# LSTM encoder and decoder in one kernel: gates and cells of both recurrences in PSUM, one bank per stream and gate kind, and one common value for f's two waits

## The chip, the cores and the metric

One core of one Trainium2 chip runs the whole program. The metric is the device time of one execution in microseconds (us). The engines are called PE (TensorE, with PEld for its weight loads), DVE (VectorE), ACT (ScalarE), POOL (GpSimd) and SP (SyncE).

## The reference

Six blocks follow one another on a batch of 4 sequences: a token mixer with gamma weights over 1024 positions; after 77 text rows are appended (T = 1101), an LSTM encoder and decoder; a mixture of 64 experts; a graph attention; and a feed-forward with top-k selection. The change lies in the LSTM block:

```python
def step(carry, xw):
    h, c = carry
    z = xw + h @ U                       # h: [4, 128], U: [128, 512]
    i, f, g, o = jnp.split(z, 4, axis=-1)
    i = sigmoid(i); f = sigmoid(f); g = tanh(g); o = sigmoid(o)
    c = f * c + i * g
    h = o * jnp.tanh(c)
    return ((h, c), h)
h_fwd = _lstm(x @ Wf + bf, Uf, reverse=False)
h_bwd = _lstm(x @ Wb + bb, Ub, reverse=True)
latent = jnp.concatenate([h_fwd, h_bwd], axis=-1)   # last h of both
rep = broadcast(latent, T)
dec = _lstm(rep @ Wd + bd, Ud, return_sequences=True)
return dec @ Wo + bo
```

So there are 1101 dependent steps in the encoder, for the two directions at once, and then 1101 in the decoder, each on a state of 128 x 4 numbers.

## The kernel before

**The stages.** Each stage is a block of its own, and they follow one another. The encoder is one block with two streams, fwd and bwd (class `ScanStream`, `shared=True`), the decoder one block with one stream. `time_loop` runs the steps: a hardware loop whose body is `ENC_BODY` = 16 steps (encoder) or `BODY` = 32 steps (decoder) in straight code, and after it the steps that are left over, in straight code too. t is the step, k its place in the body; four steps are a group (`GROUP`).

**One step.** All tensors have the 128 hidden units on the partitions and the 4 sequences in the columns. The state h goes to PE in two halves of 16 bits: `out_sub` (the high part) and `out_rest` (what is left of it). U is split into three 16-bit parts. The bias and x's share of z are put into the PSUM banks ahead of time ("seeds"), and the products with U are added to them. A sigmoid is made by a tanh of half the argument; the factors of two are folded into the state.

- PE, `pe_step` (L472 to L490): waits for `hi_ready`, then eight products with out_sub for f, i and g; waits for `lo_ready`, then f's last product with out_rest, which raises `f_ready` by 1, then the rest of i and g, then o (`o_ready`). All products of it are listed under L477. The product's load of weights and its multiplication are shown as two instructions in the trace; in the compiled program they are one.
- ACT, `act_step` (L495 to L508): the tanh of f into `forget` (L497, waits for f_ready), the tanh of i and g into `cell_by` (L500), the tanh of o into out_by (L505), and after the cell is made its tanh into out_by (L508).
- DVE: `cell_add` from forget and c_half (`dve_forget`, L513, which waits for `forget_inputs`, counted up by both), the new `cell` by a scan (`dve_cell`, L519), `out_scaled` (`dve_out`, L526), `out_sub` (`dve_state`, L538), `out_rest` by a scan (`dve_low`, L547), and `c_half`, half of the new cell for the step to come (`dve_half`, L534). The decoder also keeps h in 32 bits (`dve_full`, L542), and POOL copies it to `hist`, four steps at a time.

**Where things lie.** In the encoder forget, cell_by and cell lie in SBUF; in the decoder forget and cell_by in SBUF, cell in PSUM. Each stream has two PSUM banks for z of f, two for z of i, g and (encoder) o, used in turn by groups of four steps; the decoder has two more for o.

**Seeds of the encoder** (L787 for the three products with x, L789 for the bias). Behind each stream's pe_step, in each step, PE issues the four products that seed one gate of the group to come, into the other bank: f's products clear the bank in its turn. The x columns are addressed by t, so in the loop PE's sequencer works out an address for each new group, four times in a body. They are not waited for: the banks in use are others.

**Order in a step of the encoder.** The queues of the engines are in program order. PE: fwd's pe_step, fwd's seed, bwd's pe_step, bwd's seed. ACT: fwd's act_step, bwd's. DVE: bwd out_sub, fwd cell_add, bwd out_rest, fwd cell, fwd out_scaled, fwd c_half, fwd out_sub, bwd cell_add, fwd out_rest, bwd cell, bwd out_scaled, bwd c_half. So the streams run half a step apart.

Two places outside the recurrences matter for that: `turn_gamma` in the first stage (L182: the wait for gamma's DMA comes first, the one for the emptied PSUM buffer second), and the graph attention's L1685 (`low_done` first, then `prob_done`, which ACT raises at L1605).

## Time and profile before

| | |
|---|---|
| median of 3 runs | 4452.66 us (4449.1 to 4455.22) |
| profiled execution | 4455.51 us |
| its span in the profile | 4453.8 us |
| mean granted clock of PE | 0.531 of full speed |
| busy: PE / PEld / DVE / ACT / POOL | 67% / 55% / 66% / 46% / 7% |
| instructions | 181,421 |

The page describes one execution. Busy time is the sum of the durations on an engine, and an engine may be busy without setting the end. A multiplication and the load of the next one's weights overlap. The mean duration of an instruction runs from its start to its end, and the next on the same engine may start a little before that. Of the granted clock, 1.0 is 2.4 GHz; in both recurrences it stands at 0.50, which is 1.2 GHz.

### The profile page before, as it was taken

The page shows a single profiled execution, that of the slowest core. Times are in us where ns is not written, and L with a number is a line of the kernel's source. Part 1 is how long each engine was busy: PE and PEld are TensorE (multiplying, and loading weights), DVE is VectorE, ACT ScalarE, POOL GpSimd, SP SyncE. Part 2 cuts the span into 40 slices and gives each one's busy share as a digit, 9 for nine tenths or more (in the row PEclk, how much of TensorE's full clock was granted, in tenths as well). Part 3 has the DMA queues.
Part 4 walks back from the last instruction along what each step waited for, and adds up shares of the span by engine and source line. Part 5 has one row for each costly group of instructions (what it writes and reads, how often), then busy time and mean ns, then how long its engine had stood idle before and what let it go on. Part 6 is the DMA issues. An engine that isn't in the chain of part 4 may idle for free. (4 is left out here: it accounts for less than half of the span.)

```text
span 4453.8 us, 181421 instructions
## 1 busy us (share of the span) xinstructions
PE 2995.3 (67%) x66333; PEld 2469.7 (55%) x66335; DVE 2944.2 (66%) x21838; ACT 2038.3 (46%) x13497; POOL 311.6 (7%) x662
## 2 busy tenths in 40 slices
PE   7969999999999999994444444444444443284476
PEld 3348888888888888884333333333333333184222
DVE  1268888888888888885555555555555556221387
ACT  1057777777777777773333333333333331011143
POOL 5000000000000000000000000000000000534200
PEclk8755555555555555555555555555555555555586
DMA  2020000000000000002000000000000000032000
GB/s 71 0 82 0 0 0 0 0 0 0 0 0 0 0 0 0 0 0 39 0 0 0 0 0 0 0 0 0 0 0 0 0 0 1 20 86 47 10 0 12
DMA packets 77975, 41.25 MB, mean 9 GB/s; under 512 B 64928, under 2 KB 72160, under 8 KB 76896
## 3 DMA queue, kind: packets, MB, share of 16 engines
q1 hardware_dynamic: 55361, 31.38, 2.6%
q10 hardware_dynamic: 17952, 4.46, 0.4%
q0 software_dynamic: 4608, 4.73, 0.4%
q8 instruction: 29, 0.48, 0.0%
q14 instruction: 25, 0.20, 0.0%
HBM read 23.60 MB, written 16.95 MB: 9 GB/s over the span
## 5 line engine op out<-in xcount | busy, mean ns | idle before, releaser
L477 PE MATMUL z_f_dec<-out_sub_dec,U 128*128 128x4 f16 x3303 | 266.1, 173 | 932.2 <-DVE out_sub_dec L538 932.1
L477 PEld LDWEIGHTS z_f_dec<-out_sub_dec,U 128*128 128x128 bf16 (+1 forms) x3303 | 175.1, 109 | 1033.8 <-DVE out_sub_dec L538 1033.8
L497 ACT ACTIVATE forget_dec<-z_f_dec 128x4 f32<-128x4 f32 x1101 | 191.0, 174 | 770.0 <-PE z_f_dec L477 770.0
L477 PE MATMUL z_ig_bwd<-out_sub_bwd,U 128*128 128x4 f16 x9909 | 530.1, 166 | 0.0
L477 PE MATMUL z_ig_fwd<-out_sub_fwd,U 128*128 128x4 f16 x9909 | 511.1, 166 | 2.0 <-issue 2.0
L513 DVE SCALAR_TENSOR_TENSOR cell_add_dec<-forget_dec,c_half_dec 128x4 f32<-128x4 f32 x1101 | 182.2, 165 | 467.5 <-ACT forget_dec L497 467.5
L477 PEld LDWEIGHTS z_ig_bwd<-out_sub_bwd,U 128*128 128x128 bf16 (+1 forms) x9909 | 457.7, 105 | 0.0
L477 PEld LDWEIGHTS z_ig_fwd<-out_sub_fwd,U 128*128 128x128 bf16 (+1 forms) x9909 | 442.7, 104 | 2.1 <-issue 2.1
L477 PE MATMUL z_ig_dec<-out_sub_dec,U 128*128 128x4 f16 x6606 | 360.7, 166 | 0.0
L508 ACT ACTIVATE out_by_fwd<-cell_fwd 128x4 f32<-128x4 f32 x1101 | 229.1, 208 | 220.7 <-DVE cell_fwd L519 220.7
L477 PE MATMUL z_ig_fwd<-out_rest_fwd,U 128*128 128x4 f16 x3303 | 329.6, 166 | 0.0
L477 PE MATMUL z_ig_bwd<-out_rest_bwd,U 128*128 128x4 f16 x3303 | 329.5, 166 | 0.0
L508 ACT ACTIVATE out_by_dec<-cell_dec 128x4 f32<-128x4 f32 x1101 | 193.7, 176 | 296.0 <-DVE cell_dec L519 296.0
L508 ACT ACTIVATE out_by_bwd<-cell_bwd 128x4 f32<-128x4 f32 x1101 | 229.1, 208 | 212.0 <-DVE cell_bwd L519 212.0
L538 DVE TENSOR_TENSOR out_sub_dec<-out_scaled_dec,out_by_dec 128x4 f16<-128x4 f32 x1102 | 188.3, 171 | 192.0 <-ACT out_by_dec L508 192.0
L477 PE MATMUL z_f_fwd<-out_sub_fwd,U 128*128 128x4 f16 x3303 | 263.4, 173 | 66.0 <-DVE out_sub_fwd L538 0.3
L477 PEld LDWEIGHTS z_ig_dec<-out_sub_dec,U 128*128 128x128 bf16 (+1 forms) x6606 | 292.5, 104 | 0.0
L477 PE MATMUL z_f_bwd<-out_sub_bwd,U 128*128 128x4 f16 x3303 | 265.7, 173 | 37.2 <-DVE out_sub_bwd L538 14.9
L477 PEld LDWEIGHTS z_ig_bwd<-out_rest_bwd,U 128*128 128x128 f16 x3303 | 259.3, 104 | 0.0
L477 PEld LDWEIGHTS z_ig_fwd<-out_rest_fwd,U 128*128 128x128 f16 x3303 | 258.8, 104 | 0.0
L477 PEld LDWEIGHTS z_f_fwd<-out_sub_fwd,U 128*128 128x128 bf16 (+1 forms) x3303 | 173.0, 108 | 142.5 <-DVE out_sub_fwd L538 140.8
L538 DVE TENSOR_TENSOR out_sub_bwd<-out_scaled_bwd,out_by_bwd 128x4 f16<-128x4 f32 x1101 | 188.3, 171 | 94.5 <-ACT out_by_bwd L508 22.2
(363 smaller groups left out, 10670.6 us busy)
## 6 DMA issues: line engine op xcount, KB each, us to landing
raw<-slots SPq DMA_DIRECT2D x68, 128.0 KB, 2.3
slots<-zeros SPq DMA_DIRECT2D x8, 1024.0 KB, 10.1
answers<-res ACTq DMA_DIRECT2D x34, 128.0 KB, 2.1
gamma<-in_L_tok_d_gamma_batched SPq DMA_DIRECT2D x8, 512.0 KB, 7.9
expert_w<-in_L_ffn_W SPq DMA_DIRECT2D x1, 2048.0 KB
slots<-XN,slot POOLq DMA_INDIRECT x72, 2.1
got<-answers,slot POOLq DMA_INDIRECT x72, 2.4
out_h<-R SPq DMA_DIRECT2D x4, 256.0 KB
```

What stands on the lines that cost most here:

```text
L477: return pe.matmul(out, U[part][:, g * H:(g + 1) * H], h, start=False, stop=last, skip_group_check=True)
L497: act.activation(self.forget[:, :], self.z_of(k, 1), ACT.Tanh, scale=1.0 / Z_SCALE)\
L508: act.activation(self.out_by[:, :, 2], self.cell[:, :, 2], ACT.Tanh, scale=0.5).then_inc(self.state_inputs, 1)
L513: dve.scalar_tensor_tensor(self.cell_add[:, :, 2], self.forget[:, :], 1.0, self.c_half[:, :], ALU.add, ALU.mult).then_inc(self.cell_inputs, 1)
L538: dve.tensor_tensor(self.out_sub[:, :, 2], self.out_scaled[:, :], self.out_by[:, :, 2], ALU.mult)\
```

## The change

It touches both recurrences. Each stream gets one PSUM bank `state` for cell and forget and one bank `gates` for cell_by. In the encoder z of f has one bank for two, z of i, g and o too, and each bank holds the 16 steps of a body; the seeds are put in order anew: a table says at which place k of the body which gates of which group are seeded (one at most places, three at k = 7, none at k = 4 and 5), they wait for `o_done` of the same step and stream, bwd's come behind fwd's pe_step of the step after, and fwd's behind bwd's pe_step. The bias comes ahead of the x products. f's last product raises f_ready by 2 for 1, and ACT waits ahead of f's tanh for f_ready and for forget_inputs, both for the value 2t + 3. bwd's c_half goes behind fwd's cell, and fwd's behind bwd's cell. The decoder's body is 24 steps for 32, and its first c_half is made ahead of the loop.

```diff
--- before.py
+++ after.py
@@ -38,11 +38,12 @@
 H = 128
 GATES = 4
 GROUP = 4
-BODY = 8 * GROUP
+BODY = 6 * GROUP
 ENC_BODY = 4 * GROUP
+PASS = ENC_BODY
 LOOPS = T // BODY
 TAIL = T - LOOPS * BODY
-FRONT = BODY
+FRONT = 8 * GROUP
 
 
 H_SCALE = 4096.0
@@ -411,23 +412,25 @@
         def sem(name):
             return ctx.enter_context(nc.semaphore(name + tag))
 
-        def banks(name):
-            return [ctx.enter_context(nc.psum_tensor(f"{name}{i}{tag}", [P, BANK], F32)) for i in range(2)]
+        def bank(name):
+            return ctx.enter_context(nc.psum_tensor(name + tag, [P, BANK], F32))
 
         self.reverse, self.shared = reverse, shared
-        self.forget = sb("forget", [P, B])
-        self.cell_by = sb("cell_by", [P, B, 3])
+        state, gates = bank("state"), bank("gates")
+        self.cell = state[:, 0:3 * B].rearrange("p (b k) -> p b k", k=3)
+        self.forget = state[:, 4 * B:5 * B]
+        self.cell_by = gates[:, 0:3 * B].rearrange("p (b k) -> p b k", k=3)
         self.cell_add = sb("cell_add", [P, B, 3])
-        self.cell = sb("cell", [P, B, 3]) if shared else \
-            ctx.enter_context(nc.psum_tensor("cell" + tag, [P, BANK], F32))[:, 0:3 * B].rearrange("p (b k) -> p b k", k=3)
         self.c_half = sb("c_half", [P, B])
         self.out_by = sb("out_by", [P, B, 3])
         self.out_sub = sb("out_sub", [P, B, 3], F16)
         self.out_rest = sb("out_rest", [P, B, 3], F16)
         self.out_scaled = sb("out_scaled", [P, B])
-        self.z_f = banks("z_f")
-        self.z_ig = banks("z_ig")
-        self.z_o = self.z_ig if shared else banks("z_o")
+        if shared:
+            self.z_f, self.z_ig = [bank("z_f")], [bank("z_igo")]
+            self.z_o = self.z_ig
+        else:
+            self.z_f, self.z_ig, self.z_o = ([bank(f"{n}{i}") for i in range(2)] for n in ("z_f", "z_ig", "z_o"))
         self.hi_ready = sem("hi_ready")
         self.lo_ready = sem("lo_ready")
         self.f_ready = sem("f_ready")
@@ -450,20 +453,26 @@
 
     def z_of(self, k, g, width=B):
         bank, pitch, at = self.columns(g)
-        s = GROUP - 1 - k % GROUP if self.reverse else k % GROUP
+        if self.shared:
+            s = k % PASS
+            if self.reverse:
+                s += GROUP - 1 - 2 * (k % GROUP)
+            return bank[0][:, s * pitch + at:s * pitch + at + width]
+        s = k % GROUP
         return bank[k // GROUP % 2][:, s * pitch + at:s * pitch + at + width]
 
-    def z_group(self, group, g, gates=1):
+    def z_group(self, k, g):
 
         bank, pitch, at = self.columns(g)
-        z = bank[group % 2][:, 0:GROUP * pitch].rearrange("p (t n) -> p t n", t=GROUP)
-        return z[:, :, at:at + gates * B]
+        z = bank[0][:, k % PASS * pitch:(k % PASS + GROUP) * pitch].rearrange("p (t n) -> p t n", t=GROUP)
+        return z[:, :, at:at + B]
 
     def clear(self, dve):
 
-        dve.memset(self.cell_by[:, :, :], 0.0)
-        dve.memset(self.cell_add[:, :, :], 1.0)
-        dve.memset(self.c_half[:, :], 0.0).then_inc(self.forget_inputs, 1)
+        dve.memset(self.cell_by[:, :, :], 0.0).then_inc(self.cell_inputs, 2)
+        dve.memset(self.cell_add[:, :, :], 1.0).then_inc(self.forget_inputs, 2)
+        dve.memset(self.cell[:, :, :], 0.0).then_inc(self.f_ready, 1)
+        dve.memset(self.forget[:, :], 0.0).then_inc(self.o_done, 1)
         dve.memset(self.out_sub[:, :, :], -H_SCALE)
         dve.memset(self.out_scaled[:, :], 0.0).then_inc(self.state_inputs, 1)
         dve.memset(self.out_by[:, :, :], 0.0).then_inc(self.state_inputs, 1)
@@ -481,7 +490,7 @@
             for part in parts:
                 product(out, g, part, high, False)
         pe.wait_ge(self.lo_ready, t + 1)
-        product(f, 1, 0, low, True).then_inc(self.f_ready, 1)
+        product(f, 1, 0, low, True).then_inc(self.f_ready, 2)
         product(g_out, 2, 0, high, False)
         product(i_out, 0, 0, low, True)
         ins = product(g_out, 2, 0, low, True)
@@ -493,7 +502,8 @@
 
 
     def act_step(self, act, t, k):
-        act.wait_ge(self.f_ready, t + 1)
+        act.wait_ge(self.f_ready, 2 * t + 3)
+        act.wait_ge(self.forget_inputs, 2 * t + 3)
         act.activation(self.forget[:, :], self.z_of(k, 1), ACT.Tanh, scale=1.0 / Z_SCALE)\
            .then_inc(self.forget_inputs, 1)
         act.wait_ge(self.ig_ready, t + 1)
@@ -509,28 +519,25 @@
 
 
     def dve_forget(self, dve, t):
-        dve.wait_ge(self.forget_inputs, 2 * (t + 1))
+        dve.wait_ge(self.forget_inputs, 2 * (t + 2))
         dve.scalar_tensor_tensor(self.cell_add[:, :, 2], self.forget[:, :], 1.0, self.c_half[:, :],
                                  ALU.add, ALU.mult).then_inc(self.cell_inputs, 1)
 
     def dve_cell(self, dve, t):
 
-        dve.wait_ge(self.cell_inputs, 2 * (t + 1))
+        dve.wait_ge(self.cell_inputs, 2 * (t + 2))
         dve.tensor_tensor_scan(self.cell[:, :, :].rearrange("p b k -> p (b k)"),
                                self.cell_by[:, :, :].rearrange("p b k -> p (b k)"),
                                self.cell_add[:, :, :].rearrange("p b k -> p (b k)"), 0.0, ALU.mult, ALU.add)\
            .then_inc(self.cell_done, 1)
 
     def dve_out(self, dve, t):
-        dve.wait_ge(self.o_done, t + 1)
+        dve.wait_ge(self.o_done, t + 2)
         dve.tensor_scalar(self.out_scaled[:, :], self.out_by[:, :, 1], 1.0, H_SCALE, ALU.add, ALU.mult)\
            .then_inc(self.state_inputs, 1)
 
     def dve_half(self, dve, t):
-        if self.shared:
-            dve.wait_ge(self.cell_done, t + 1)
-        else:
-            dve.wait_ge(self.state_inputs, 2 * (t + 2))
+        dve.wait_ge(self.state_inputs, 2 * (t + 2))
         dve.tensor_scalar(self.c_half[:, :], self.cell[:, :, 2], 0.5, None, ALU.mult).then_inc(self.forget_inputs, 1)
 
     def dve_state(self, dve, t):
@@ -775,29 +782,42 @@
 
     @block.tensor
     def _(pe):
-        def seed(d, group, first_t, gates):
+        def seed(d, first_t, k, gates, clears=False):
 
             s = streams[d]
             base = FRONT + first_t if d == 0 else FRONT + T - GROUP - first_t
             pairs = [(W, x[:, :, bass.ds(base, GROUP)].rearrange("p b t -> p t b"))
                      for W, x in ((cells.W12[d], x1), (cells.W12[d], x2), (cells.W13[d], x31))]
-            for g in gates:
-                out = s.z_group(group, g)
+            for n, g in enumerate(gates):
+                out = s.z_group(k, g)
+                pe.matmul(out, cells.bias[d][:, g * H:(g + 1) * H], pick[:, :].rearrange("p (t n) -> p t n", t=GROUP),
+                          start=(clears and n == 0), stop=False, skip_group_check=True)
                 for i, (W, x) in enumerate(pairs):
-                    pe.matmul(out, W[:, g * H:(g + 1) * H], x, start=(g in (0, 1) and i == 0), stop=False,
-                              skip_group_check=True)
-                pe.matmul(out, cells.bias[d][:, g * H:(g + 1) * H], pick[:, :].rearrange("p (t n) -> p t n", t=GROUP),
-                          start=False, stop=True, skip_group_check=True)
-
+                    pe.matmul(out, W[:, g * H:(g + 1) * H], x, start=False, stop=(i == 2), skip_group_check=True)
+
+
+        seeds = {15: ((1,), 16), 0: ((0,), 4), 1: ((2,), 4), 2: ((3,), 4), 3: ((1,), 4),
+                 6: ((1,), 8), 7: ((0, 2, 3), 8), 8: ((0,), 12), 9: ((2,), 12), 10: ((3,), 12), 11: ((1,), 12),
+                 12: ((0,), 16), 13: ((2,), 16), 14: ((3,), 16)}
+        CLEARS = {(1,): 16, (0, 2, 3): 8}
+
+        def seeds_behind(d, t, k):
+
+            if k in seeds:
+                gates, at = seeds[k]
+                pe.wait_ge(streams[d].o_done, t + 2)
+                seed(d, t - k + at, at, gates, CLEARS.get(gates) == at)
+
+        seed(0, 0, 0, (1,), True)
         for d in range(2):
-            seed(d, 0, 0, range(GATES))
+            seed(d, 0, 0, (0, 2, 3), True)
 
         def step(t, k, j):
-            for d, s in enumerate(streams):
-                s.pe_step(pe, U[d], t, k)
-
-
-                seed(d, k // GROUP + 1, t - k % GROUP + GROUP, [k % GROUP])
+            fwd, bwd = streams
+            fwd.pe_step(pe, U[0], t, k)
+            seeds_behind(1, t - 1, (k - 1) % PASS)
+            bwd.pe_step(pe, U[1], t, k)
+            seeds_behind(0, t, k)
 
         time_loop(pe, step, ENC_BODY)
 
@@ -821,6 +841,7 @@
             s.clear(dve)
         fwd.dve_state(dve, -1)
         fwd.dve_low(dve, -1)
+        fwd.dve_half(dve, -1)
 
         def step(t, k, j):
 
@@ -828,14 +849,14 @@
             fwd.dve_forget(dve, t)
             bwd.dve_low(dve, t - 1)
             fwd.dve_cell(dve, t)
+            bwd.dve_half(dve, t - 1)
             fwd.dve_out(dve, t)
-            fwd.dve_half(dve, t)
             fwd.dve_state(dve, t)
             bwd.dve_forget(dve, t)
             fwd.dve_low(dve, t)
             bwd.dve_cell(dve, t)
+            fwd.dve_half(dve, t)
             bwd.dve_out(dve, t)
-            bwd.dve_half(dve, t)
 
         time_loop(dve, step, ENC_BODY)
         for d, s in enumerate(streams):
@@ -930,6 +951,7 @@
         s.clear(dve)
         s.dve_state(dve, -1)
         s.dve_low(dve, -1)
+        s.dve_half(dve, -1)
 
         def step(t, k, j):
             s.dve_forget(dve, t)
```

## Rows read from the trace of the kernel before

**Rows 1.** Engines by stretch, the two loops: us (instructions), clock, DMA, GB/s
```profile
277.00:2011.00 1734.00, 1626.01 (x44072) 1456.44 (x44071) 1545.94 (x13225) 1245.27 (x8810) 1.67 (x1) 0.50 0.01 5
...
2017.00:3677.00 1660.00, 726.18 (x20102) 624.50 (x20098) 962.34 (x7712) 592.83 (x4405) 54.66 (x277) 0.50 0.02 3
```

**Rows 2.** Timeline, one decoder step: start us, duration, engine, instruction
```profile
3000.97 0.17 DVE L538 TENSOR_TENSOR out_sub_dec<-out_scaled_dec,out_by_dec 128x4 f16<-128x4 f32 x1 [0.17 <-ACT out_by_dec L508]
...
3001.18 0.18 DVE L547 TENSOR_TENSOR_SCAN out_rest_dec<-out_by_dec,out_sub_dec 128x12 f16<-128x12 f32 x1
...
3001.28 0.14 DVE L534 TENSOR_SCALAR c_half_dec<-cell_dec 128x4 f32<-128x4 f32 x1
...
3001.41 0.10 PEld L477 LDWEIGHTS z_f_dec<-out_rest_dec,U 128*128 128x128 f16 x1
...
3001.64 0.17 ACT L497 ACTIVATE forget_dec<-z_f_dec 128x4 f32<-128x4 f32 x1 [0.70 <-PE z_f_dec L477]
...
3001.85 0.17 DVE L513 SCALAR_TENSOR_TENSOR cell_add_dec<-forget_dec,c_half_dec 128x4 f32<-128x4 f32 x1 [0.42 <-ACT forget_dec L497]
```

**Rows 3.** Timeline of part of an encoder step, in the loop
```profile
1500.90 0.18 DVE L519 TENSOR_TENSOR_SCAN cell_fwd<-cell_by_fwd,cell_add_fwd 128x12 f32<-128x12 f32 x1
...
1501.00 0.15 DVE L526 TENSOR_SCALAR out_scaled_fwd<-out_by_fwd 128x4 f32<-128x4 f32 x1
...
1501.23 0.17 ACT L497 ACTIVATE forget_bwd<-z_f_bwd 128x4 f32<-128x4 f32 x1
...
1501.36 0.17 DVE L538 TENSOR_TENSOR out_sub_fwd<-out_scaled_fwd,out_by_fwd 128x4 f16<-128x4 f32 x1
```

**Rows 4.** Timeline of DVE at the encoder's end: fwd's out_sub, 15 steps apart
```profile
1987.45 0.17 DVE L538 TENSOR_TENSOR out_sub_fwd<-out_scaled_fwd,out_by_fwd 128x4 f16<-128x4 f32 x1
...
2010.45 0.17 DVE L538 TENSOR_TENSOR out_sub_fwd<-out_scaled_fwd,out_by_fwd 128x4 f16<-128x4 f32 x1
```

**Rows 5.** Timeline of PE in the encoder loop: seed products and what follows them
```profile
1500.58 0.17 PE L789 MATMUL z_ig_fwd<-pick,bias 128*128 128x16 bf16 x1
...
1500.79 0.16 PEld L477 LDWEIGHTS z_f_bwd<-out_sub_bwd,U 128*128 128x128 bf16 x3
...
1501.58 0.24 PE L477 MATMUL z_f_fwd<-out_sub_fwd,U 128*128 128x4 f16 x3
...
1502.84 0.34 PEld L787 LDWEIGHTS z_ig_bwd<-x,W 128*128 128x128 bf16 x3
...
1503.21 0.16 PEld L477 LDWEIGHTS z_f_fwd<-out_sub_fwd,U 128*128 128x128 bf16 x3
```

**Rows 6.** Groups by shape: busy us, mean ns | idle before, releaser
```profile
L508 ACT ACTIVATE out_by_bwd<-cell_bwd 128x4 f32<-128x4 f32 x1101 | 229.1, 208 | 212.0 <-DVE cell_bwd L519 212.0
...
L508 ACT ACTIVATE out_by_dec<-cell_dec 128x4 f32<-128x4 f32 x1101 | 193.7, 176 | 296.0 <-DVE cell_dec L519 296.0
...
L519 DVE TENSOR_TENSOR_SCAN cell_dec<-cell_by_dec,cell_add_dec 128x12 f32<-128x12 f32 x1101 | 211.5, 192 | 37.4
...
L519 DVE TENSOR_TENSOR_SCAN cell_fwd<-cell_by_fwd,cell_add_fwd 128x12 f32<-128x12 f32 x1101 | 201.7, 183 | 2.1 <-ACT cell_by_fwd L500 2.1
...
L519 DVE TENSOR_TENSOR_SCAN cell_bwd<-cell_by_bwd,cell_add_bwd 128x12 f32<-128x12 f32 x1101 | 183.6, 167 | 0.0
...
L281 DVE TENSOR_TENSOR v_rows<-tok_v,tok_bv 128x512 f32<-128x512 f32 x4 | 2.8, 693 | 66.2 <-PE tok_v L206 66.2
...
L1447 DVE TENSOR_TENSOR R<-R,got 128x576 f32<-128x576 f32 x8 | 6.1, 758 | 0.3
```

**Rows 7.** Timeline of ACT and PE in the first stage, where gammaT is made
```profile
36.24 1.02 ACT L269 ACTIVATE gammaT<-tok_a 128x1024 f32<-128x1024 f32 x1 [0.27 <-PE tok_a L182]
...
37.38 0.86 PEld L182 LDWEIGHTS tok_a<-ident,gamma 128*128 128x128 f32 x8 [0.43 <-issue]
```

**Rows 8.** Timeline of ACT and DVE in the graph attention
```profile
4279.26 1.12 ACT L1605 ACTIVATE ga_prob<-ga_arg 128x1101 f32<-128x1101 f32 x1 [5.23 <-DVE ga_arg L1685]
...
4280.49 1.37 DVE L1685 SCALAR_TENSOR_TENSOR ga_arg<-ga_hi,ga_f,ga_tmp 128x1101 f32<-128x1101 f32 x1 [0.47 <-ACT ga_prob L1605]
```

## The prediction

> **What bounds the kernel now.** I read the page first (no engine near its full span, so shares of busy time will not say what a change is worth), then the engines' busy time by stretch, the timeline of a few steps, the groups by shape, and last the places where an instruction stands behind two waits.
>
> The stretches show where the time is: the encoder loop takes 1734.0 us and the decoder loop 1660.0 us of 4453.8 [rows 1]. Both make 1101 steps, so 1.575 and 1.508 us a step.
>
> The decoder's timeline is one chain with nothing beside it. In starts: out_sub 3000.97, out_rest 3001.18, the weight load of f's last product 3001.41, f's tanh 3001.64, cell_add 3001.85 [rows 2], and 0.63 later, over cell and its tanh, the next out_sub. That is 0.21 + 0.23 + 0.23 + 0.21 + 0.63 = 1.51. The load waits for out_rest, which ends 0.05 ahead of it (3001.18 + 0.18). So **each hand-off of this chain is paid 1101 times**, and 0.01 us a step is 11 us.
>
> The encoder has the same chain in each of its two streams, which run half a step apart. In the straight code at its end 15 steps take 23.00 us [rows 4], 1.533 each: 0.02 more than the decoder, since its cell lies in SBUF. In the loop a step is 0.042 longer still, 0.67 per 16 steps. Most of that comes where PE works out the addresses of a new group: there the loads of bwd's three x products take 0.34 us, and fwd's products start at 1503.21 after 1501.58 [rows 5], 1.63 later and not 1.53. That happens four times in 16 steps; the rest is the loop's turn.
>
> **The change part by part.**
>
> (a) *cell to PSUM (encoder).* The tanh that reads it falls from 208 ns to the decoder's 176; the scan that writes it rises from 183 (fwd) or 167 (bwd) to 192 [rows 6]. On the chain -0.032 + 0.017 (the mean of 9 and 25) = -0.015 us a step.
>
> (b) *forget and cell_by to PSUM (all streams).* The DVE instructions that read them read SBUF too (c_half, cell_add). One PSUM input beside an SBUF one buys nothing in the nearest rows: v_rows (PSUM and SBUF, 512 columns) takes 693 ns, R (two SBUF inputs, 576 columns) 758; the 65 ns between them are the 64 columns, so the fixed part is the same [rows 6]. I take 0, with 32 ns, as of ACT's read, for the bound of a gain and 9 ns for that of a loss. What ACT gains or loses by writing PSUM no row shows. Nearest: ACT's read is 32 ns cheaper from PSUM, DVE's write up to 25 ns dearer to PSUM [rows 6]. So -0.032 to +0.025; the engine is ACT, which gains by PSUM when it reads, so I take half of that, -0.015, on f's link. In the encoder cell_by is as late as cell_add, and has the same gain.
>
> The Trainium skill (ScalarE: Activation LUTs, Step-by-step: what each stage is for) says that ScalarE reaches a PSUM destination sooner than an SBUF one. By it the sign of that term holds; no row here shows its size.
>
> (c) *f_ready counts by two.* This term decides. f's last product waits for lo_ready, and now adds 2 when it is done. 
> PE's rows show what such a hand-off costs. With the wait on the product, out_rest's end and the load are 0.05 apart [rows 2]. At L182, where the count that comes last stands on the instruction in front, gammaT ends at 36.24 + 1.02 = 37.26 and the load starts at 37.38: 0.12 [rows 7]. DVE agrees: ga_prob ends at 4280.38, L1685, for which that count stands in front, starts at 4280.49, 0.11 [rows 8]; with the wait on the instruction cell_add starts 0.04 after forget's end [rows 2]. So +0.07 us on the link from out_rest to f, in every step of both loops. Nothing lies beside it, as out_rest is the last thing that f waits for. Behind it on PE's queue stand the rest of i, g and o, the seeds and the other stream's products: all shift by the same 0.07, so cell_by keeps its place beside cell_add. Bounds: 0 (the two fit on one instruction) and 0.08.
>
> The Trainium skill (Trainium Kernel Development and Optimization, Key Constraints) says that compute semaphores must increment by 1. It speaks against the increments by two, and gives no time.
>
> (d) *f's second wait, forget_inputs.* It is the second in the code, so it stands in front, and f_ready still rides on the tanh: free if c_half is done early. In the decoder c_half starts at 3001.28 and takes 0.14; with 0.11 for the hand-off f could start at 3001.53, and it starts at 3001.64 [rows 2]. In the encoder bwd's c_half moves behind fwd's cell: 1500.90, plus 0.10 to the next DVE start, 0.14 and 0.11 is 1501.25. bwd's f starts at 1501.23 now [rows 3], and 0.07 later by (c): covered by 0.05. Without (c) it would bind; then it costs up to 0.04 a step. fwd's out_scaled is 0.10 later, at 1501.10; it is needed at 1501.36 [rows 3].
>
> (e) *PE's order and the waits on o_done.* The same number of seed products (16 gates in 16 steps). The waits are met: fwd's o is done before out_scaled starts at 1501.00, and its seed follows bwd's products, at about 1501.22. But bwd's seeds now stand between fwd's and bwd's products, where a regular step leaves 0.21 us (1500.58 to 1500.79) and not 0.26 (that of bwd's own seed, up to 1501.58) [rows 5]; bwd's addresses are worked out five times in 16 steps, not four; and at k = 7 there are twelve products for four. A product's load is 1456.44/44071 = 0.033 us [rows 1], so eight more are 0.26, just over the gap. I sum: four address places dearer by 0.05, a fifth of 0.15, two twelve-product places of 0.08: 0.5 us per 16 steps, x 69 = 35 us. Bounds 0 and 70.
>
> (f) *Decoder body of 24 steps for 32.* Its mean of 1.508 is the step of the chain itself, so its turns cost nothing: 0, bound 1 us. The new memsets: under 1 us.
>
> **Sum.** Encoder 1101 x (-0.015 - 0.015 + 0.07) = +44, plus (e) 35: +79. Decoder 1101 x (0.07 - 0.015) = +60. Together +139 on the profiled execution's 4455.5 (span 4453.8): 4594.5. That execution is 2.8 us above the median of the runs, 4452.66, so 4591; I give **4590**.
>
> **Rivals.**
> - *A: the increment by two stays on the waiting product.* For it: a product is a weight load and a multiplication, shown as two instructions [rows 5], and the wait could ride on one and the increment on the other. Against it: the compiled program lists the two as one. Then encoder -33 + 35 = +2, decoder -16: about 4438, and down to 4370 with ACT's full 32 ns and (e) free: faster. The sign turns at the penalty p per step where 2202 p = 49.5 - 35, or 0.007 us: a tenth of what rows 7 show.
> - *B: as A, but (d) binds in the encoder.* bwd's f at 1501.25 for 1501.23, in a chain otherwise 0.03 shorter, in both half steps: +0.03 x 1101 = +33 on A: about 4471, slower by 0.4%.
> - *C: (c) holds, and (e) is twice as dear or more*, because each of PE's two turns in a step is 0.07 longer and leaves less room behind it: 4625 to 4665.
>
> **How the numbers follow.** The forecast, (c) with 4500 to 4625: 0.60, with ACT's largest gain and (e) free at its low end. C: 0.12. A: 0.22, of it 0.16 faster by over 0.2% (9 us, about what a measurement of this kernel can tell from no change) and 0.06 within it. B: 0.06. So faster 0.16, same 0.06, slower 0.78. The likeliest case's own range is 4500 to 4625; the range that leaves out no more than 2 in 10 starts within A, at 4415, and ends at 4660.
>
> **What would show it.** In the profile after, PE's load of z_f from out_rest should start 0.30 after out_rest's start, not 0.23; forget's tanh should take some 159 ns, not 174; the encoder's cell tanh 176; the encoder's steps should be longest around k = 0, 1, 7 and 8; the decoder loop should take 1720 us and the encoder loop 1813. If the load still follows by 0.23, A is true and the forecast fails at (c). If a tanh into PSUM takes 174 or more, (b) fails.

## The result, and the profile after

The changed kernel takes 4552.26 us (median of 4 runs, 4549.0 to 4554.0); the kernel before, run beside it, 4453.94 (4449.1 to 4459.58). The ratio is 1.0222, with a 95% interval of 1.0207 to 1.0236: **slower, by 98 us**. The forecast was slower, 4590, with 4415 to 4660 as its range: the sign was right, and the size 38 us too large.

The stretches of the two loops, of the kernel before and of the changed one, each from fwd's first out_sub to the two h_last (encoder) and from the decoder's first out_sub to the stage behind it. Columns as in [rows 1]: the length in us, then busy time of PE, PEld, DVE, ACT and POOL, granted clock, DMA share, GB/s. Before:

```profile
277.24:2011.03 1733.79, 1625.77 (x44066) 1456.20 (x44062) 1545.73 (x13217) 1245.06 (x8810) 1.43 (x1) 0.50 0.01 5
2017.09:3680.56 1663.47, 726.10 (x20099) 624.41 (x20095) 962.28 (x7709) 592.83 (x4405) 54.58 (x276) 0.50 0.02 3
```

After:

```profile
272.90:2055.36 1782.46, 1725.44 (x44054) 1556.44 (x44050) 1489.40 (x13220) 1267.16 (x8809) 1.22 (x1) 0.50 0.01 5
2061.57:3778.84 1717.27, 803.42 (x20095) 701.60 (x20094) 956.58 (x7711) 594.44 (x4405) 54.13 (x276) 0.50 0.01 3
```

The encoder is 48.7 us longer and the decoder 53.8. PE's clock is the same, 0.50, so nothing of this is the clock's. The first stage ends 4.3 us earlier (272.90 for 277.24). No line of it was edited, and in the profiles of the kernels below it ends anywhere from 271.5 to 282.4; I take that as no part of the change. 48.7 + 53.8 - 4.3 = 98.2; the spans differ by 98.3 (4552.1 and 4453.8).

One decoder step after, from the timeline (start, duration, engine, line); it answers to [rows 2]:

```profile
3101.20 0.17 DVE L545 TENSOR_TENSOR out_sub_dec<-out_scaled_dec,out_by_dec 128x4 f16<-128x4 f32 x1 [0.17 <-ACT out_by_dec L518]
...
3101.40 0.18 DVE L554 TENSOR_TENSOR_SCAN out_rest_dec<-out_by_dec,out_sub_dec 128x12 f16<-128x12 f32 x1
...
3101.50 0.14 DVE L541 TENSOR_SCALAR c_half_dec<-state_dec 128x4 f32<-128x4 f32 x1
...
3101.70 0.10 PEld L486 LDWEIGHTS z_f_dec<-out_rest_dec,U 128*128 128x128 f16 x1
...
3101.93 0.16 ACT L507 ACTIVATE state_dec<-z_f_dec 128x4 f32<-128x4 f32 x1 [0.77 <-PE z_f_dec L486]
...
3102.12 0.16 DVE L523 SCALAR_TENSOR_TENSOR cell_add_dec<-state_dec,c_half_dec 128x4 f32<-128x4 f32 x1 [0.48 <-ACT state_dec L507]
...
3102.75 0.17 DVE L545 TENSOR_TENSOR out_sub_dec<-out_scaled_dec,out_by_dec 128x4 f16<-128x4 f32 x1 [0.17 <-ACT out_by_dec L518]
```

From out_sub to out_rest 0.20, to the load of f's last product **0.30** (0.23 before), to f's tanh 0.23 (0.23), to cell_add **0.19** (0.21), and 0.63 to the next out_sub (0.63): 1.55. The whole change of the decoder's step, +0.049 (53.8 / 1101), is +0.07 in front of the load and -0.02 in the tanh.

The encoder in its loop; it answers to [rows 3], with fwd's chain shown from one out_sub to the next:

```profile
1500.29 0.17 DVE L545 TENSOR_TENSOR out_sub_fwd<-out_scaled_fwd,out_by_fwd 128x4 f16<-128x4 f32 x1
1500.45 0.16 DVE L523 SCALAR_TENSOR_TENSOR cell_add_bwd<-state_bwd,c_half_bwd 128x4 f32<-128x4 f32 x1
...
1500.53 0.17 DVE L554 TENSOR_TENSOR_SCAN out_rest_fwd<-out_by_fwd,out_sub_fwd 128x12 f16<-128x12 f32 x1
...
1500.82 0.10 PEld L486 LDWEIGHTS z_f_fwd<-out_rest_fwd,U 128*128 128x128 f16 x1
...
1501.05 0.16 ACT L507 ACTIVATE state_fwd<-z_f_fwd 128x4 f32<-128x4 f32 x1
...
1501.24 0.16 DVE L523 SCALAR_TENSOR_TENSOR cell_add_fwd<-state_fwd,c_half_fwd 128x4 f32<-128x4 f32 x1
...
1501.32 0.17 DVE L554 TENSOR_TENSOR_SCAN out_rest_bwd<-out_by_bwd,out_sub_bwd 128x12 f16<-128x12 f32 x1
...
1501.87 0.17 DVE L545 TENSOR_TENSOR out_sub_fwd<-out_scaled_fwd,out_by_fwd 128x4 f16<-128x4 f32 x1
```

The same links, but out_rest starts 0.24 after out_sub and not 0.20: bwd's cell_add starts in between, at 0.16, and out_rest stands behind it on DVE's queue and starts 0.08 after it. bwd's out_rest stands behind fwd's cell_add in the same way (1501.24, 1501.32). A clean step takes 1.583 here; before it took 1.533 [rows 4].

What ACT's instructions take, by shape (count, busy us, mean ns, idle before). Two groups of the kernel before that write SBUF:

```profile
L500 ACT ACTIVATE cell_by_dec<-z_ig_dec 128x8 f32<-128x8 f32 x1101 | 200.4, 182 | 0.0
...
L497 ACT ACTIVATE forget_dec<-z_f_dec 128x4 f32<-128x4 f32 x1101 | 191.0, 174 | 770.0 <-PE z_f_dec L477 770.0
```

The groups of the changed kernel:

```profile
L518 ACT ACTIVATE out_by_bwd<-state_bwd 128x4 f32<-128x4 f32 x1101 | 193.1, 175 | 197.5 <-DVE state_bwd L529 197.5
...
L510 ACT ACTIVATE gates_dec<-z_ig_dec 128x8 f32<-128x8 f32 x1101 | 178.4, 162 | 0.0
...
L507 ACT ACTIVATE state_dec<-z_f_dec 128x4 f32<-128x4 f32 x1101 | 174.0, 158 | 846.0 <-PE z_f_dec L486 846.0
```

The same tanh takes 158 ns for 174 into PSUM, and that of i and g 162 for 182. The cell's tanh in the encoder reads PSUM now, 175 for 208 [rows 6]. Against it stand the encoder's scans, which write PSUM, 190 for 183 and 167 [rows 6]; DVE's groups between 300 and 3600 us:

```profile
L529 DVE TENSOR_TENSOR_SCAN state_bwd<-gates_bwd,cell_add_bwd 128x12 f32<-128x12 f32 x1090 | 207.4, 190 | 0.1
L529 DVE TENSOR_TENSOR_SCAN state_fwd<-gates_fwd,cell_add_fwd 128x12 f32<-128x12 f32 x1089 | 206.5, 190 | 0.0
```

Of the prediction's other signs, the encoder's cell tanh (175 ns, where 176 were expected) and the decoder (1717 us for 1720) came out, and the encoder did not (1782 for 1813). Nor did the places of its longest steps. fwd's step, by its place k in the body and in the median of the 68 passes, takes 1.87 at k = 0, over the loop's turn, and then 1.63 at k = 2, 1.62 at 4, 1.65 at 10 and 1.60 at 14; at k = 1, 7 and 8 it takes the clean 1.58.

In the compiled program of the changed kernel the wait stands where the prediction had put it; f's last product carries the increment alone:

```
L492  PE EventSemaphore wait:S[lo_ready_dec]>=R[PE_tmp_4195]
L486  PE Matmult out=[z_f1_dec+12 ...] in=[out_rest_dec+2 ..., U20+128 ...]  update:S[f_ready_dec]+=2
```

### The profile page after: what moved, and what is told of

The parts are those of the page before. It is cut to its first block and busy times, and to the rows that moved or that the text cites. A ratio compares the mean times of both kernels' runs of the same rounds, so it can differ in the third digit from the quotient of the medians.

```text
span 4552.1 us, 190557 instructions
## 1 busy us (share of the span) xinstructions
PE 3164.5 (70%) x66330; PEld 2647.2 (58%) x66331; DVE 2882.1 (63%) x21843; ACT 2061.8 (45%) x13497; POOL 310.0 (7%) x662
## 5 line engine op out<-in xcount | busy, mean ns | idle before, releaser
L486 PE MATMUL z_igo_fwd<-out_sub_fwd,U 128*128 128x4 f16 x9909 | 593.3, 166 | 0.3 <-issue 0.3
L486 PE MATMUL z_igo_bwd<-out_sub_bwd,U 128*128 128x4 f16 x9909 | 589.9, 166 | 0.3 <-issue 0.3
L486 PEld LDWEIGHTS z_igo_fwd<-out_sub_fwd,U 128*128 128x128 bf16 (+1 forms) x9909 | 487.2, 104 | 0.4 <-issue 0.4
L486 PEld LDWEIGHTS z_igo_bwd<-out_sub_bwd,U 128*128 128x128 bf16 (+1 forms) x9909 | 482.6, 104 | 0.5 <-issue 0.5
L486 PE MATMUL z_igo_fwd<-out_rest_fwd,U 128*128 128x4 f16 x3303 | 330.9, 166 | 3.6 <-issue 3.6
L486 PE MATMUL z_igo_bwd<-out_rest_bwd,U 128*128 128x4 f16 x3303 | 330.3, 166 | 0.0
L518 ACT ACTIVATE out_by_dec<-state_dec 128x4 f32<-128x4 f32 x1101 | 193.2, 175 | 272.2 <-DVE state_dec L529 272.1
L518 ACT ACTIVATE out_by_fwd<-state_fwd 128x4 f32<-128x4 f32 x1101 | 193.2, 175 | 207.1 <-DVE state_fwd L529 207.1
L486 PEld LDWEIGHTS z_igo_fwd<-out_rest_fwd,U 128*128 128x128 f16 x3303 | 262.3, 106 | 3.7 <-issue 3.7
L486 PEld LDWEIGHTS z_igo_bwd<-out_rest_bwd,U 128*128 128x128 f16 x3303 | 261.5, 105 | 0.1
```

The costliest lines, as they stand in the source:

```text
L486: return pe.matmul(out, U[part][:, g * H:(g + 1) * H], h, start=False, stop=last, skip_group_check=True)
L518: act.activation(self.out_by[:, :, 2], self.cell[:, :, 2], ACT.Tanh, scale=0.5).then_inc(self.state_inputs, 1)
```

## The experiments

Ten kernels, each timed in turn with the kernel before. "Changed" is the changed kernel, "a_pair" the second experiment. A clean step is the median step of a loop. Loop times are read from their profiles between the same two instructions as above.

**b_inc2: the kernel before, with the increment by two alone.**

```diff
-        product(f, 1, 0, low, True).then_inc(self.f_ready, 1)
+        product(f, 1, 0, low, True).then_inc(self.f_ready, 2)
-        act.wait_ge(self.f_ready, t + 1)
+        act.wait_ge(self.f_ready, 2 * t + 2)
```

> The kernel before with nothing changed but f's last product, which raises f_ready by 2 (ACT waits for 2t + 2). Theory: +0.07 us in each of 2202 steps, 4453 + 154 = 4607, above the changed kernel, whose other parts gave back some 55 us. Rival: 4453.

Measured: 4623.4 us, ratio 1.0385 (1.0367 to 1.0402): +173 us, 0.078 a step. Its loops and one decoder step:

```profile
277.80:2112.64 1834.84, 1781.36 (x44066) 1594.31 (x44062) 1630.84 (x13217) 1332.07 (x8810) 1.42 (x1) 0.50 0.01 5
2118.71:3858.26 1739.55, 802.97 (x20099) 701.16 (x20095) 961.04 (x7709) 596.27 (x4405) 54.55 (x276) 0.50 0.01 3
```

```profile
3099.91 0.18 DVE L547 TENSOR_TENSOR_SCAN out_rest_dec<-out_by_dec,out_sub_dec 128x12 f16<-128x12 f32 x1
...
3100.20 0.11 PEld L477 LDWEIGHTS z_f_dec<-out_rest_dec,U 128*128 128x128 f16 x1
...
3100.44 0.17 ACT L497 ACTIVATE forget_dec<-z_f_dec 128x4 f32<-128x4 f32 x1 [0.77 <-PE z_f_dec L477]
```

The load starts 0.29 after out_rest here (0.23 before), the tanh 0.24 after the load as ever. The decoder pays 76.1 us for it, 0.069 a step, and the encoder 101.1, 0.092. Term (c) by itself is real, and larger than forecast in the encoder.

**a_pair: the changed kernel, its common value kept, without an increment by two.**

```diff
-        product(f, 1, 0, low, True).then_inc(self.f_ready, 2)
-        product(g_out, 2, 0, high, False)
+        product(f, 1, 0, low, True).then_inc(self.f_ready, 1)
+        product(g_out, 2, 0, high, False).then_inc(self.f_ready, 1)
-        dve.memset(self.cell[:, :, :], 0.0).then_inc(self.f_ready, 1)
+        dve.memset(self.cell[:, :, :], 0.0).then_inc(self.f_ready, 2)
```

> The changed kernel's common value kept, without an increment by two: f's last product raises f_ready by 1 and the product behind it by 1 more (the count starts at 2). Theory: as a_inc1 within 5 us, 4398 to 4431; if a second register value for ACT's second wait costs something in a_inc1, this one is faster by that. Rival (two increments have to be made before ACT goes on, or the count itself costs): 4450 to 4550.

Measured: **4390.9 us**, ratio 0.9865 (0.9849 to 0.9882), the fastest of all: 161 us below the changed kernel and 60 below the kernel before.

```profile
277.58:1969.78 1692.20, 1608.40 (x44055) 1441.01 (x44051) 1403.16 (x13221) 1188.55 (x8810) 1.21 (x1) 0.50 0.01 5
1976.00:3619.39 1643.39, 727.86 (x20094) 626.27 (x20094) 957.56 (x7710) 592.53 (x4405) 54.15 (x276) 0.50 0.02 3
```

Against the changed kernel the encoder is 90.3 us shorter (0.082 a step) and the decoder 73.9 (0.067). Against the kernel before they are 41.6 and 20.1 shorter. So the rest of the change, taken together, was a gain, and (c) alone turned it. The time is 7 us below the range expected, since that was built on a_inc1, which turned out to have a cost of its own.

**a_inc1: the changed kernel, increment by one, a value of its own for each wait.**

```diff
-        product(f, 1, 0, low, True).then_inc(self.f_ready, 2)
+        product(f, 1, 0, low, True).then_inc(self.f_ready, 1)
-        act.wait_ge(self.f_ready, 2 * t + 3)
+        act.wait_ge(self.f_ready, t + 2)
         act.wait_ge(self.forget_inputs, 2 * t + 3)
```

> The changed kernel with f's last product raising f_ready by 1 again (ACT then waits for t + 2 of f_ready and 2t + 3 of forget_inputs). Theory (the increment by two puts lo_ready's wait in front of the product, 0.07 us a step): 2202 x 0.07 = 154 us less than the changed kernel's 4552, so 4398, and in both loops the load follows out_rest's start by 0.23. In the encoder f's second wait may bind then, up to 0.03 a step: 4398 to 4431. Rival (the increment is free; something else, the second wait or the waits on o_done, costs the 100 us): 4545 to 4555.

Measured: 4531.4 us, ratio 1.0183 (1.0166 to 1.02). Both expectations missed, by over 100 us and by 14.

```profile
271.51:2020.81 1749.30, 1654.74 (x44054) 1486.31 (x44050) 1426.55 (x13220) 1155.23 (x8809) 1.21 (x1) 0.50 0.01 5
2027.04:3754.39 1727.35, 725.38 (x20094) 623.79 (x20094) 953.55 (x7710) 538.21 (x4405) 54.62 (x276) 0.50 0.01 3
```

The wait on PE is cured, and another link is late:

```profile
3101.98 0.18 DVE L554 TENSOR_TENSOR_SCAN out_rest_dec<-out_by_dec,out_sub_dec 128x12 f16<-128x12 f32 x1
...
3102.22 0.10 PEld L486 LDWEIGHTS z_f_dec<-out_rest_dec,U 128*128 128x128 f16 x1
...
3102.52 0.16 ACT L507 ACTIVATE state_dec<-z_f_dec 128x4 f32<-128x4 f32 x1 [0.78 <-PE z_f_dec L486]
```

The load follows out_rest by 0.24 again, but f's tanh now starts 0.30 after the load and not 0.23. The compiled program shows why. ACT has to work out 2t + 3, and the first wait in the code, that on f_ready, rides on the instruction that works it out:

```
L506  ACT FusedRegOps wait:S[f_ready_dec]>=R[tmp_5119]   tmp_5124 = tmp_5089 * 2 + 3
L507  ACT Activation  wait:S[forget_inputs_dec]>=R[tmp_5124] ...
```

So the second value is worked out once f is there, and the tanh comes after it. In the straight code behind the loops the values are constants, nothing is worked out, and the decoder's step is a_pair's 1.49 again, for 1.57 in the loop:

```profile
3748.77 0.17 DVE L545 TENSOR_TENSOR out_sub_dec<-out_scaled_dec,out_by_dec 128x4 f16<-128x4 f32 x1 [0.17 <-ACT out_by_dec L518]
...
3750.26 0.17 DVE L545 TENSOR_TENSOR out_sub_dec<-out_scaled_dec,out_by_dec 128x4 f16<-128x4 f32 x1 [0.17 <-ACT out_by_dec L518]
```

With a wait in front it is otherwise: b_inc2's decoder step is 1.575 in the loop and in the straight code, so there it is not the working out of a value that costs.

In the encoder only fwd has the late tanh. bwd, behind it on ACT's queue, waits for the numbers that fwd has had worked out, and its tanh starts 0.24 after the load:

```profile
1501.92 0.10 PEld L486 LDWEIGHTS z_f_bwd<-out_rest_bwd,U 128*128 128x128 f16 x1
...
1502.16 0.16 ACT L507 ACTIVATE state_bwd<-z_f_bwd 128x4 f32<-128x4 f32 x1
```

The late value costs 84.0 us in the decoder against a_pair (0.076 a step) and 57.1 in the encoder (0.052). The common value of the change is what avoids it: there the value is worked out before either wait. The increment by two was the price paid for the common value, and it is higher: the changed kernel is 21 us slower than a_inc1.

**a_inc1_front: as a_inc1, with lo_ready's wait put in front by a second wait.**

```diff
+        pe.wait_ge(self.hi_ready, t + 1)
         pe.wait_ge(self.lo_ready, t + 1)
         product(f, 1, 0, low, True).then_inc(self.f_ready, 1)
```

> As a_inc1, but PE waits ahead of f's last product for hi_ready (long met) and then for lo_ready, so that lo_ready's wait stands on an instruction in front although the increment is one. Tells the place of the wait from the size of the increment. Theory (the place of the wait costs): 4552, as the changed kernel. Rival (an increment by two is itself dearer for whoever waits on it): as a_inc1, 4398 to 4431.

Measured: 4712.1 us, ratio 1.0584 (1.0567 to 1.0602). The absolute figure missed, since a_inc1, on which it was built, did.

```profile
277.45:2127.24 1849.79, 1767.92 (x44054) 1570.19 (x44050) 1490.36 (x13220) 1217.46 (x8810) 1.21 (x1) 0.50 0.01 5
2133.45:3939.17 1805.72, 802.92 (x20095) 701.20 (x20094) 957.01 (x7711) 539.03 (x4405) 54.60 (x276) 0.50 0.01 2
```

Against a_inc1 it is 181 us more: 78.4 in the decoder (0.071 a step) and 100.5 in the encoder (0.091). These are b_inc2's two prices again, with an increment of one. It is the place of the wait that costs, not the size of the increment.

**a_next2: the increment by two on the next product, which waits for nothing.**

```diff
-        product(f, 1, 0, low, True).then_inc(self.f_ready, 2)
-        product(g_out, 2, 0, high, False)
+        product(f, 1, 0, low, True)
+        product(g_out, 2, 0, high, False).then_inc(self.f_ready, 2)
```

> The changed kernel's increment by two put on the product behind f's last one, which waits for nothing; f's last product keeps its wait and raises nothing. Theory (two does no harm where no wait stands on the same instruction): a_pair's time and one product's load more on the chain, 2202 x 0.03 = 66 us: 4457. Rival (an increment by two costs wherever it stands): 4552 or more.

Measured: 4445.5 us, ratio 0.9990 (0.9981 to 0.9999). Against a_pair +55, 0.028 a step in the decoder and 0.023 in the encoder: the one product by which f is told of late. In the decoder f's tanh starts 0.26 after the load, for 0.23. The increment by two itself costs nothing that shows.

**a_pair_swap: as a_pair, ACT's two waits in the other order.**

```diff
-        act.wait_ge(self.f_ready, 2 * t + 3)
         act.wait_ge(self.forget_inputs, 2 * t + 3)
+        act.wait_ge(self.f_ready, 2 * t + 3)
```

> As a_pair, with ACT's two waits ahead of f's tanh in the other order in the code: forget_inputs first, f_ready second, the same value for both. The wait that is met last then stands on an instruction in front. Theory (the place of the last wait costs on ACT as it does on PE): 2202 x 0.07 = 154 us more than a_pair's 4391, 4545. Rival (on ACT a wait in front is free, and what cost 0.064 a step in a_inc1 is the second register value): 4391.

Measured: 4525.4 us, ratio 1.0167 (1.015 to 1.0184): +134 on a_pair (+154 were expected), 0.058 a step in the decoder and 0.063 in the encoder. In the decoder f's tanh starts 0.29 after the load, for 0.23. ACT pays for a wait in front as PE does, a little less. Two lines in the other order are worth 3% of the kernel.

**a_pair_sb: as a_pair, with tensors moved back to SBUF: the decoder's forget and cell_by, the encoder's cell.**

```diff
-        self.cell = state[:, 0:3 * B].rearrange("p (b k) -> p b k", k=3)
-        self.forget = state[:, 4 * B:5 * B]
+        self.cell = sb("cell", [P, B, 3]) if shared else state[:, 0:3 * B].rearrange("p (b k) -> p b k", k=3)
+        self.forget = state[:, 4 * B:5 * B] if shared else sb("forget", [P, B])
...
-        self.cell_by = gates[:, 0:3 * B].rearrange("p (b k) -> p b k", k=3)
+        self.cell_by = gates[:, 0:3 * B].rearrange("p (b k) -> p b k", k=3) if shared else sb("cell_by", [P, B, 3])
```

> As a_pair, with two moves back to SBUF that are read apart by stretch: in the decoder forget and cell_by (cell stays in PSUM), in the encoder cell (forget and cell_by stay in PSUM). Theory: ACT's writes to PSUM are worth 0.016 us a step, so the decoder's step goes from 1.49 back to 1.506; the encoder's cell costs its tanh 0.032 and gives its scan at most 0.015 back, so 1.49 becomes 1.505 to 1.52. In all 18 + 17 to 33 us: 4425 to 4442. Rival (the step got shorter by something else than where the tensors lie): 4391.

Measured: 4434.0 us, ratio 0.9961 (0.9947 to 0.9975), +43 on a_pair.

```profile
275.07:1991.02 1715.95, 1615.21 (x44054) 1442.97 (x44050) 1386.67 (x13219) 1227.25 (x8810) 1.21 (x1) 0.50 0.01 5
1997.23:3659.37 1662.14, 728.08 (x20096) 626.36 (x20094) 960.95 (x7711) 593.53 (x4405) 54.15 (x276) 0.50 0.02 3
```

The encoder takes 23.8 us more than a_pair's, 0.022 a step: what the cell in PSUM is worth. The decoder takes 18.8 more, 0.017: what forget and cell_by in PSUM are worth; 0.016 of it is the link from f's tanh to cell_add. Both as expected.

**b_shift: the kernel before, with bwd's seed behind fwd's next pe_step.**

```diff
-            for d, s in enumerate(streams):
-                s.pe_step(pe, U[d], t, k)
-                seed(d, k // GROUP + 1, t - k % GROUP + GROUP, [k % GROUP])
+            fwd.pe_step(pe, U[0], t, k)
+            behind(1, t - 1, k - 1)
+            bwd.pe_step(pe, U[1], t, k)
+            behind(0, t, k)
```

> The kernel before with one change to PE's order in the encoder: bwd's seed stands behind the next step's pe_step of fwd, so both streams' seeds follow one another's products as in the changed kernel. The prediction's term (e) says that the gap there is 0.05 us shorter, at four address places in 16 steps: 69 x 0.2 = 14 us, 4451 becomes 4465. Rival (the address work of two streams stands in two different gaps either way): 4447 to 4455.

Measured: 4429.9 us, ratio 0.9949 (0.9932 to 0.9965): 22 us **faster**, not slower, and not the same.

```profile
277.38:1991.81 1714.43, 1607.10 (x44062) 1429.64 (x44058) 1534.17 (x13217) 1235.56 (x8810) 1.43 (x1) 0.50 0.01 5
1997.88:3661.18 1663.30, 725.97 (x20099) 624.28 (x20095) 961.70 (x7709) 592.82 (x4405) 54.18 (x276) 0.50 0.02 3
```

The decoder is untouched (1663.3); the encoder is 19.4 us shorter. In its loop 15 of 16 steps take 1.53 to 1.54, and only the one over the loop's turn is longer (1.81). In the kernel before four others of the 16 take 1.60 to 1.63 too (k = 1, 5, 9 and 13), behind the places where PE works out bwd's addresses. In the compiled program bwd's addresses take more register instructions than fwd's, and before they stand in the same gap as the step's own count; with the shift the count shares its gap with fwd's. That the room of a gap is what makes the difference is argued from this, not tried.

**a_order: the changed kernel, DVE's queue turned in the encoder: out_rest ahead of the other stream's cell_add.**

```diff
             fwd.dve_state(dve, t)
-            bwd.dve_forget(dve, t)
             fwd.dve_low(dve, t)
+            bwd.dve_forget(dve, t)
```

(and the same for the other stream)

> The changed kernel with DVE's order in the encoder altered: each stream's out_rest stands ahead of the other stream's cell_add, not behind it. In the changed kernel out_rest starts 0.24 after out_sub and not 0.20, because the other stream's cell_add starts in between, at 0.16. If it is that queueing that makes the encoder's step 0.027 longer than the decoder's, then with the order turned cell_add must wait until 0.30 after the other's out_sub: half a step becomes 0.30 + 0.63 = 0.93, the step 1.86, and the time 4552 + 1101 x 0.28 = 4860. Rival (the 0.027 come from PE's queue): the step stays at 1.56 to 1.60, 4525 to 4570.

Measured: 4848.0 us, ratio 1.0885 (1.0867 to 1.0903), 12 us from the sum made ahead.

```profile
1500.67 0.17 DVE L545 TENSOR_TENSOR out_sub_bwd<-out_scaled_bwd,out_by_bwd 128x4 f16<-128x4 f32 x1
1500.87 0.18 DVE L554 TENSOR_TENSOR_SCAN out_rest_bwd<-out_by_bwd,out_sub_bwd 128x12 f16<-128x12 f32 x1
1500.98 0.17 DVE L523 SCALAR_TENSOR_TENSOR cell_add_fwd<-state_fwd,c_half_fwd 128x4 f32<-128x4 f32 x1
...
1501.61 0.17 DVE L545 TENSOR_TENSOR out_sub_fwd<-out_scaled_fwd,out_by_fwd 128x4 f16<-128x4 f32 x1
```

From bwd's out_sub to fwd's cell_add 0.31, and to fwd's out_sub 0.94: half a step, as worked out from the order of the queue. So the two streams' places in DVE's queue do set the step once they come near one another. It also shows that the order in use is the better one, and that the 0.04 for which out_rest waits are not to be had back by turning it.

**a_pair_body: as a_pair, 32 steps in both loop bodies.**

```diff
-BODY = 6 * GROUP
-ENC_BODY = 4 * GROUP
-PASS = ENC_BODY
+BODY = 8 * GROUP
+PASS = 4 * GROUP
+ENC_BODY = 2 * PASS
```

> As a_pair with longer loop bodies: 32 steps in both loops for 16 (encoder) and 24 (decoder). Encoder: in a_pair the step over the loop's turn takes 1.82 where the others take 1.49, 0.33 more, once in 16 steps; with half as many turns 34 x 0.33 = 11 us less. Decoder: its turns cost nothing, as the prediction had it for 24 against 32: 0. So a_pair's 4391 becomes 4380. Rival (longer code has to be brought in again at each turn, and the turn gets as much dearer): 4391 or more.

Measured: 4599.2 us, ratio 1.0334 (1.032 to 1.0348): +208 on a_pair. The decoder takes 1643.39 with 24 steps and with 32, to the last digit; all of it is the encoder.

```profile
272.38:2173.71 1901.33, 1601.63 (x44055) 1431.57 (x44051) 1408.28 (x13220) 1193.74 (x8809) 1.21 (x1) 0.50 0.03 10
2179.93:3823.32 1643.39, 726.19 (x20094) 624.65 (x20094) 955.26 (x7710) 592.26 (x4405) 54.49 (x276) 0.50 0.02 3
```

DVE's timeline, two out_sub of fwd that follow one another over the loop's turn:

```profile
1545.95 0.17 DVE L545 TENSOR_TENSOR out_sub_fwd<-out_scaled_fwd,out_by_fwd 128x4 f16<-128x4 f32 x1
...
1554.42 0.17 DVE L545 TENSOR_TENSOR out_sub_fwd<-out_scaled_fwd,out_by_fwd 128x4 f16<-128x4 f32 x1
```

8.47 us for a step of 1.49. In between PE stands still twice, for nothing that the profile shows it waiting for ("issue"), and it does so at each turn:

```profile
1550.23 0.24 PE L486 MATMUL z_f_fwd<-out_sub_fwd,U 128*128 128x4 f16 x3 [4.09 <-issue]
...
1553.49 0.17 PE L486 MATMUL z_igo_fwd<-out_rest_fwd,U 128*128 128x4 f16 x1 [2.81 <-issue]
```

And the DMA queue that brings instructions (packets, MB, share):

```profile
q8 instruction: 463, 7.59, 0.7%
```

It moved 29 packets and 0.48 MB in a_pair and in the kernel before. The body of 32 encoder steps is brought in again at each of its 33 turns, for 209 / 33 = 6.3 us each. The rival was right for the encoder and wrong for the decoder.

## Why the prediction was right, and where it was off

The loops' account by the experiments, beside the prediction's sum, in us:

| term | encoder: predicted | measured | decoder: predicted | measured |
|---|---|---|---|---|
| (a) cell in PSUM | -16.5 | -23.8 (a_pair_sb) | | |
| (b) forget, cell_by in PSUM | -16.5 | about -19 | -16.5 | -18.8 (a_pair_sb) |
| (c) increment by two | +77 | +90.3 (changed - a_pair) | +77 | +73.9 |
| (d), (e) second wait, seeds | +35 | about +1 | 0 | -1.3 (all that is left) |
| sum | +79 | +48.7 | +60 | +53.8 |

The two "about" go together: a_pair's encoder is 41.6 below before, of which 23.8 are (a); with the decoder's 18.8 for (b), 1 is left for (d) and (e). The trace bears the 19 out: fwd's cell_add starts 0.191 after its tanh in a_pair and 0.207 before, which is 18 us in 1101 steps.

- **(c) decided, as forecast, and by the mechanism forecast.** The wait stands in front of the product, the load starts 0.30 after out_rest, and rival A, which hung on the two fitting on one instruction, was false. The estimate of 0.07 from two places outside the recurrences holds in the decoder (0.067 to 0.071 in three comparisons). In the encoder it is 0.082 to 0.092. The prediction said that all shifts by the same 0.07 there; it followed PE's queue, and missed that on DVE's queue fwd's out_rest stands behind bwd's cell_add, which the lengthened chain brings 0.16 after out_sub, and out_rest to 0.24. a_order shows that this order has such a hold.
- **Why (c) is dearer in the encoder can be added up.** The two streams hang on one another in a ring: out_rest, load, tanh and cell_add of fwd, then, 0.08 later on DVE's queue, out_rest of bwd, its load, tanh and cell_add, and 0.08 later fwd's next out_rest. In the changed kernel half of the ring is 0.71 + 0.08 (1500.53 to 1501.24 to 1501.32), the whole 1.58, and that is its clean step, 1.583; a stream alone would take the decoder's 1.555. In medians of the other traces the ring comes to 1.62 in b_inc2, 1.57 in a_pair_swap and 1.66 in a_inc1_front, and so does the clean step. Before it comes to 1.50 and in a_pair to 1.47, and there the stream's own chain is longer (1.53 and 1.49) and sets the step. a_inc1 fits too: only fwd is late, the ring comes to 1.55, and the step is fwd's own 1.57. The late wait lies in the ring twice and in the chain once, so it costs more once the ring has caught up with the chain. The cell does not lie in the ring: (a) was measured in a_pair, where the chain sets the step. In the changed kernel a chain longer by its 0.022 would still be no longer than the ring (1.555 + 0.022 for 1.58), so by this sum, which no run tries, (a) brings next to nothing there; the table costs (c) last, with (a) already in.
- **The rule on increments.** The Trainium skill (Trainium Kernel Development and Optimization, Key Constraints) has compute semaphores go up by 1. An increment by two works in every run here that has one. Where no wait shares its instruction (a_next2) it costs nothing; where one does (b_inc2) it costs 173 us, and there the runs bear the advice out.
- **(e) failed.** This is the step that made the forecast 38 us too high. It summed 35 us from a gap taken to be 0.05 shorter; the runs show about nothing. Read from the steps themselves: what fwd's steps take above the clean one adds up to 44 us over the loop before, 38 in the changed kernel and 49 in a_pair, so -6 and +5. b_shift, the shift of bwd's seeds alone, has the opposite sign: -19 us. What is left of the change's seeds (the group of twelve products, the fifth address place) then takes about 20 back; which part of it does, no run tells. It is not plainly the twelve products: the two places that the prediction priced at 0.08 for them, k = 7 and 8, take a clean step. The bounds, 0 to 70, held the term at their very edge. The 0.05 had been read from one row on each side of a regular step, and the direction was taken for granted from it. The 1.63 beside it was the dearest of the four address places (1.60 to 1.63), which make up about half of the 0.67 that the loop had over the clean steps, not most of it.
- **(a) and (b) had the right sign**, and the tanh into PSUM takes 158 ns, where 159 were expected. (a) is worth 0.022 a step and not 0.015. The Trainium skill (ScalarE: Activation LUTs, Step-by-step: what each stage is for) has ScalarE reach PSUM sooner than SBUF; the trace agrees, by 16 ns for 4 columns and 20 ns for 8.
- **(d) stayed hidden.** In a_pair, where (c) no longer covers it, the encoder's clean step is 1.49, the decoder's own: the second wait is free there too, and rival B was false. The price of this wait lay where the prediction had not looked. It needs a second number, and a_inc1 shows 0.05 to 0.08 a step for working that out between the two waits. The prediction took the common value as given and never asked what it saves.
- **(f) is zero**: 1643.39 with either body.

## What to carry to other kernels

On a chain that is paid a thousand times, look where each wait ends up in the compiled program: the one that is met last has to ride on the instruction itself. An increment other than one, a second wait written after it, or a second value to be worked out each moves it to another instruction in front, for 0.05 to 0.09 us a time here, where moving a tensor to PSUM brought 0.02. With two streams on one queue, add up the ring through both as well as the chain of each: the longer of the two is the step. When a change mixes gains and one such loss, cost them apart: here the rest of the change was worth 60 us, and two increments by one in place of one by two kept it.

## What was not expected of the hardware

- A wait in front costs the same kind of time on PE (0.067 to 0.092 us a step) and on ACT (0.058 to 0.063).
- A register instruction that carries the late wait costs as much (0.076 in the decoder; 0.052 in the encoder, where one stream of two has it).
- A loop body can be too long to stay where it is: the encoder's of 32 steps is fetched anew at each turn (463 packets on the instruction queue for 29, 6.3 us a turn), while the decoder's of 32 steps is not. The decoder issues 18 products a step and the encoder 40 (20,102 and 44,072 in 1101 steps [rows 1]); that the length of the code is what tells them apart is argued from this, and from PE standing still twice a turn.
